# A recommendation tower on 8 cores: slab 1's pairwise products made by TensorE transposes, with the last blocks' rows and VectorE's opening order rearranged

### Which function is being tuned?

```python
e = stack([tbl_f[ids[:, f]] for f in range(32)], axis=1)      # (1024, 32 fields, 32 dims)
prev = e
for W in (filter_0, filter_1):                                # to 128 units each
    z = einsum('bhd,bmd->bhmd', e, prev).reshape(b, h * m, d)
    prev = relu(einsum('bpd,pn->bnd', z, W[0])); outs.append(prev)
z = concatenate(outs, axis=1).sum(-1)                         # (1024, 256)
h = concatenate([z, dense_ctx], axis=1)
h = relu(h @ W_top1 + b_top1); h = relu(h @ W_top2 + b_top2)
y = h @ W_top3
```

### Which lines change?

`EARLY` goes from 1 to 2, so slab 1 is made like slab 0, in full width and through the one bank `layer1_ps`: its five multiplications, transposes and copies stand two steps apart (multiplications one) among slab 0's steps. Last blocks are now made for slabs 2 and 3, 4 and 5, 6 and 7 at once (before: 1 and 2, 3 and 4, 5 and 6, and 7 alone), with the two slabs' rows interleaved in place of one behind the other. Slab 2's pairs stand at leads 42 to 29 in place of 36 to 28. VectorE opens with half 0's transposes and products, ahead of the folding of filter 0; the low parts of filter 1 come after both halves' products. GpSimd's gathers for slabs 1 and 2 wait for slightly later events, and PE has 48 warm-up transposes in place of 40.

```diff
-EARLY = 1
+EARLY = 2
-GATHER_AT = [0, 2, 4, 6]
+GATHER_AT = [1, 3, 5, 7]
...
 EARLY_LEAD = {
-    1: LEAD | NO_TURN | {"x0": [22], "pairs": [18, 16, 14, 12, 10], "last high": [9], "last low": [8],
-                         "layer 1": [14, 12, 10, 8, 6], "finish": [4], "low": [3], "sum": [-17]},
-    2: LEAD | NO_TURN | {"pairs": [36, 34, 32, 30, 28]},
+    1: LEAD | {"x0": [28], "multiply": [28, 27, 26, 25, 24], "copy": [26, 24, 22, 20, 18],
+               "transpose": [24, 22, 20, 18, 16], "layer 1": [14, 13, 12, 11, 10], "finish": [7], "low": [6],
+               "sum": [-17], "pairs": [], "last high": [], "last low": []},
+    EARLY: LEAD | {"pairs": [42, 39, 36, 33, 29], "last high": [27], "last low": [25],
+                   "multiply": [], "copy": [], "transpose": []},
 }
-WARM_UP = 40
+WARM_UP = 48
-W1_LOW = [2, 2, 5]
-W0_LAST_AT = 1
-W0_HIGH_AT, W0_LOW_AT = 4, 7
+W1_LOW = [2, 4]
+W0_LAST_AT = 3
+W0_HIGH_AT, W0_LOW_AT = 8, 17
...
-            block, which, m = np.unravel_index(np.arange(P), (P // FIELDS, TWO, LAST_FIELDS))
+            block, m, which = np.unravel_index(np.arange(P), (P // FIELDS, LAST_FIELDS, TWO))
...
-    return min(3 * SLAB_GATHERS + PACE * min(tile, TILES) + max(tile - TILES, 0), GATHERS)
+    return min((EARLY + 1) * SLAB_GATHERS + PACE * min(tile, TILES) + max(tile - TILES, 0), GATHERS)
...
-                                     fields(n, first, two, [row, LAST_FIELDS])).then_inc(last_loaded[n], 16)
+                                     fields(n, first, [row, LAST_FIELDS], two)).then_inc(last_loaded[n], 16)
...
             gather(SLAB_GATHERS)
-            pool.wait_ge(copied_vector, len(VECTOR_COPIES))
+            pool.wait_ge(multiplied, HALVES * CHUNKS)
             gather(SLAB_GATHERS + 1)
-            pool.wait_ge(multiplied, HALVES * CHUNKS)
+            pool.wait_ge(transposed, HALVES * CHUNKS)
             gather(SLAB_GATHERS + 2)
-            pool.wait_ge(transposed, HALVES * CHUNKS)
+            pool.wait_ge(layer1_done, HALVES)
             gather(SLAB_GATHERS + 3)
...
+            turn_half(0)
             dve.wait_ge(fold_loaded, 16 * 2)
...
-            lowered = 0
-            for half in range(HALVES):
-                for k in range(lowered, W1_LOW[half]):
-                    low_w1(k)
-                lowered = W1_LOW[half]
-                transpose_twice(0, half)
-                for t in range(CHUNKS):
-                    multiply_columns(0, half, t)
-                if half > 0:
-                    split_first(half - 1)
-                for t in VECTOR_COPIES:
-                    copy_first_pairs(half, t)
-            for k in range(lowered, W1_LOW[HALVES]):
+            copy_half(0)
+            turn_half(1)
+            for k in range(W1_LOW[0]):
                 low_w1(k)
-            split_first(HALVES - 1)
-            for k in range(W1_LOW[HALVES], TILE_STEPS):
+            copy_half(1)
+            split_first(0)
+            for k in range(W1_LOW[0], W1_LOW[1]):
+                low_w1(k)
+            split_first(1)
+            for k in range(W1_LOW[1], TILE_STEPS):
                 low_w1(k)
```

More of the change, by code:

```diff
@@ L106 @@
 }
-NO_TURN = {"multiply": [], "copy": [], "transpose": []}
 EARLY_LEAD = {
-    1: LEAD | NO_TURN | {"x0": [22], "pairs": [18, 16, 14, 12, 10], "last high": [9], "last low": [8],
-                         "layer 1": [14, 12, 10, 8, 6], "finish": [4], "low": [3], "sum": [-17]},
-    2: LEAD | NO_TURN | {"pairs": [36, 34, 32, 30, 28]},
+    1: LEAD | {"x0": [28], "multiply": [28, 27, 26, 25, 24], "copy": [26, 24, 22, 20, 18],
[3 more added lines that the diff above has]
+                   "multiply": [], "copy": [], "transpose": []},
 }
-LATER_LEAD = LEAD | NO_TURN
+LATER_LEAD = LEAD | {"multiply": [], "copy": [], "transpose": []}
 FIRST_SUM_AT = 9
@@ L588, in _ @@
                 pool.wait_ge(mix_done, step + 1)
-                gather(2 * SLAB_GATHERS + i)
+                gather(EARLY * SLAB_GATHERS + i)
             for tile in range(BY_DMA):
@@ L745, in multiply_pairs @@
                     dve.wait_ge(window_loaded[n], 16 * (FULL + 1))
-                    wait(dve, layer1_done, cur1_before(n - 1))
+                    dve.wait_ge(layer1_done, cur1_before(n - 1))
                 if i < FULL:
@@ L833, in fold_last, with turn_half, copy_half @@
                                         ALU.add).then_inc(last_folded, 1)
+            def turn_half(half):
+                transpose_twice(0, half)
+                for t in range(CHUNKS):
+                    multiply_columns(0, half, t)
+            def copy_half(half):
+                for t in VECTOR_COPIES:
+                    copy_first_pairs(half, t)
+            turn_half(0)
             dve.wait_ge(fold_loaded, 16 * 2)
@@ L1079 @@
         "folds": folds[:, :, 0:FULL],
-        "tails": folds[0:LAST_FIELDS, :, FULL],
+        "tails": folds[0:TWO * LAST_FIELDS:TWO, :, FULL],
         "last_folds": folds[:, :, FULL:],
```

### What does the profiler show before the change?

The page is one execution under the profiler, slowest core; times in us unless marked ns, Lnnn a source line. Parts: engine busy times, 40 slices in busy tenths (PEclk is TensorE's granted clock), DMA queues, the critical chain, the costliest instruction groups (busy, mean ns, idle before and its releaser), DMA issues.

```text
span 262.8 us, 3834 instructions; the slowest of 8 cores (259.6 to 262.8 us)
## 1 busy us (share of the span) xinstructions
PE 235.4 (90%) x991; PEld 180.4 (69%) x991; DVE 189.6 (72%) x591; ACT 173.9 (66%) x603; POOL 164.9 (63%) x177
## 2 busy tenths in 40 slices
PE   7499959269999799989999859989998999999996
PEld 7377836157778577867778537867786768888875
DVE  0568966067858996698669398798669965778951
ACT  1258815049579865995689266986599668988622
POOL 5255627065885689959884657665755775669760
PEclk9979979858999999999999999999999999999999
DMA  4571656657455955684657955784444444444300
GB/s 117 134 213 30 181 131 131 201 113 212 79 104 116 271 113 97 148 215 80 110 99 189 275 118 97 164 230 107 97 80 80 84 80 80 81 82 90 70 0 3
DMA packets 14608, 32.19 MB, mean 123 GB/s; under 512 B 2121, under 2 KB 4458, under 8 KB 14586
## 3 DMA queue, kind: packets, MB, share of 16 engines
q0 software_dynamic: 5344, 16.26, 33.8%
q1 hardware_dynamic: 9242, 15.69, 19.4%
HBM read 15.29 MB, written 0.92 MB: 62 GB/s over the span
## 4 chain that ended last, share of the span: by engine, by line
PE 41%; DMA 21%; DVE 14%; issue 8%; POOL 7%; ACT 4%; SPq 4%; POOLq 1%; DVEq 0%
DVE prod L799 10%; PE mix L965 10%; PE mix L967 9%; PE mix L966 9%; DMA window_last<-fields_scratch 9%; PE layer_ps L944 6%; DMA fields_scratch<-land 5%; ACT prod L623 4%; SPq L465 3%; DMA land<-in_table,idx 2%; DMA tails<-in_tails 2%; DMA prod<-prod 2%; POOL part L550 2%; POOL land L500 1%; PE mix L916 1%
## 5 line engine op out<-in xcount | busy, mean ns | idle before, releaser
L623 ACT ACTIVATE prod<-mix,x 128x128 f32<-128x128 f32 x492 | 136.4, 385 | 34.8 <-PE mix L967 33.3
L799 DVE SCALAR_TENSOR_TENSOR prod<-mix,x,prod 128x128 f32<-128x128 f32 x404 | 111.1, 342 | 32.0 <-ACT prod L623 15.9
L965 PE MATMUL mix<-w_hi,cur_hi 128*128 128x512 f32 x256 | 114.6, 448 | 9.2 <-DVE prod L799 8.8
L966 PE MATMUL mix<-w_lo,cur_hi 128*128 128x512 f32 x256 | 101.4, 396 | 0.0
L967 PE MATMUL mix<-w_hi,cur_lo 128*128 128x512 f32 x256 | 101.2, 395 | 0.0
L965 PEld LDWEIGHTS mix<-w_hi,cur_hi 128*128 128x128 f32 x256 | 49.1, 192 | 28.9 <-DVE prod L799 13.0
L541 POOL DMA_DIRECT2D prod<-prod x30 | 27.7, 924 | 55.6 <-DVE prod L799 42.4
L966 PEld LDWEIGHTS mix<-w_lo,cur_hi 128*128 128x128 f32 x256 | 49.0, 191 | 15.9 <-issue 7.0
L967 PEld LDWEIGHTS mix<-w_hi,cur_lo 128*128 128x128 f32 x256 | 48.7, 190 | 10.8
L550 POOL TENSOR_TENSOR part<-prod 128x512 f32<-128x512 f32 x30 | 47.0, 1568 | 6.5 <-DMA prod<-prod 6.5
L500 POOL DMA_INDIRECT land<-in_table,idx x32 | 34.3, 1072 | 16.4 <-DVE turning L737 6.1
(11 more groups left out here) (72 smaller groups left out, 118.8 us busy)
## 6 DMA issues: line engine op xcount, KB each, us to landing
prod<-prod POOLq DMA_DIRECT2D x30, 512.0 KB, 5.1
window<-fields_scratch SPq DMA_DIRECT2D x28, 256.0 KB, 5.0
prod<-in_w SPq DMA_DIRECT2D x4, 512.0 KB, 4.9
base<-fields_scratch SPq DMA_DIRECT2D x7, 256.0 KB, 4.1
top<-in_top SPq DMA_DIRECT2D x2, 512.0 KB, 10.1
fields_scratch<-land SPq DMA_DIRECT2D x14, 64.0 KB
base_last<-fields_scratch SPq DMA_DIRECT2D x12, 64.0 KB
window_last<-fields_scratch SPq DMA_DIRECT2D x12, 64.0 KB
```

What stands on the lines that cost most here:

```text
L623: op = nc.scalar.activation(prod[:, tile % PROD_TILES, i, cols], mix[(n * STEPS + s) % MIX_BANKS][:, cols], ACT.Copy, scale=scale_of(n, j, h))
L799: nc.vector.scalar_tensor_tensor(so_far, mix[(n * STEPS + s) % MIX_BANKS][:, cols], scale_of(n, j, h), so_far, ALU.mult, ALU.add).then_inc ...
L965: nc.tensor.matmul(bank[:], hi, w1_hi[:, cols], start=True, stop=False)
L966: nc.tensor.matmul(bank[:], hi, w1_lo[:, cols], start=False, stop=False)
```

### How fast was the old version?

| | |
|---|---|
| time, median of 3 runs | 264.11 us (263.96 to 264.35) |
| profiled execution, its own time | 265.13 us |
| its span, slowest core | 262.8 us |
| busy: PE, weight loads, VectorE, ScalarE, GpSimd | 235.4, 180.4, 189.6, 173.9, 164.9 us |
| PE idle before L947 (last block's matmul), for VectorE's L760, 0 to 80 us | 7.5 us, once |
| PE idle before L944, for VectorE's L748, same stretch | 2.8 us, once |
| granted PE clock, 46 to 55 us; 55 to 60; 60 to 65 | 0.73; 0.50; 0.95 |

### What was expected?

The prediction took DMA through scratch as slab 0's bound before; after it, ScalarE about 31 us and VectorE about 32, with coupling 33, 8 less than before. So 264.1 - 8 = 256 us, range 251 to 260.5.

### Did it help?

The kernel now needs 5.3% less time.

The changed kernel takes 250.67 us (median of 4 runs, 249.58 to 250.88) against 264.23 us for the kernel before beside it: ratio 0.9472, 95% interval 0.9433 to 0.951.

The account below looks back on a forecast made before the run.

Parts of the forecast that it names:

- The bound in slab 0: Slab 0's 32 mixing steps, 41.2 us before, were said to be bound by the DMA chain, not by arithmetic.
- the round trip by scratch: In slab 0: slab 2's fields written to scratch (7.62 us), last block's windows read back (9.42 us), slab 1's layer 1 waiting.
- slab 0's length: Slab 0's mixing steps after the change: 33 us with some coupling between the engines, 8 less than before.
- the opening's 0.5 us: At the start, VectorE's first transposes no longer stand behind the fold loads; this may give another 0.5 us.
- The copies out of PSUM: In slab 0, five copies added to ScalarE's work, about 0.6 us each.
- Later slabs: After slab 0: paced as before, with one last block fewer (slab 7's own), worth little.
- 1 to 4 us of stall: Slab 2's last block needs slab 3 by step 35, near 55 us; 1 to 4 us may return, the range's upper part.
- the prediction's way to a slower time: Five copies halt three engines in layer 1; slab 3's late windows move the stall whole to slab 2: 266 us; slower 0.06.
- The clock: In slab 0 before the change: granted clock 0.73 from 46 to 55 us and 0.50 from 55 to 60.

### Why was the prediction right in its direction and wrong in its size?

**The main cause of the 13.6 us is the order of the last blocks' rows in their transfers.** In the kernel before, the transfer that fills 32 partitions of a last block ran over two slabs in its outermost dimension and 16 fields inside; in the changed kernel the 16 fields are outermost. That part alone, put into the kernel before, took it from 264.5 to 254.7 us, and taken out of the changed kernel it cost 9.8 us (250.7 to 260.5). With the old order the rows landed 9.4 us after their last issue in the kernel before and 11.4 us in the changed kernel with the rows put back; with the new one a read lands after 3.3 to 4.1. In the kernel before, the mean busy share of the 16 DMA engines was 0.13 from 43.5 to 44.0 us, when little but these reads was moving, and their packets moved two at a time; in the new order up to about 16 did. So it was a matter of spreading. By the Trainium skill, "DMA: Bandwidth & Descriptors", section "Why a DMA increments its semaphore by 16 and not by 1", the number of DMA engines for a transfer issued from SyncE is the largest one up to 16 that divides the slowest dimension of both sides. By that rule it would be 2 engines before (2 slabs against 32 partitions) and 16 after (16 fields against 32), and the traces agree with both, by two packets at a time and by up to about 16. Which engines took part was not read.

**The rest of the change, slab 1's transposes on chip and VectorE's new opening above all, gives the other 4 us.** It is 264.5 to 260.5 us with the old order of rows, 254.7 to 250.7 with the new one: the two parts add up. By the median core's span VectorE's opening is worth 1.65 us in the changed kernel and 3.2 in the kernel before, which leaves about 2 us for the transposes with all that goes along with them (other leads, gathers and pairs of slabs, not tried one by one).

**The bound in slab 0: right as an observation, wrong in its reason.** The prediction said that slab 0 waits for DMA, for slab 1's last block, and that this wait of 7.5 us goes. It does, and putting such a wait back into the changed kernel (10.5 us of PE idle) brought the time back to 263.6 us. But the prediction put the wait down to the round trip by scratch and priced only its removal. With the wait for the scratch taken away (slab 1's rows read from fixed places of the table instead) and the rows' order kept, PE still waited 6.1 us and the kernel took 262.8 us; with the order changed too, it took 249.8, with no transposes for slab 1 at all.

**The failed step that put the time outside the range is slab 0's length, 33 us in the sum, with the opening's 0.5 us beside it.** The prediction took a product step at four times the mean of one piece (4 x 385 ns and 4 x 342 ns), and so had ScalarE and VectorE at 31 and 32 us; it had no sum for PE. Four pieces take 1.15 and 1.13 us together, since they overlap; ScalarE and VectorE were busy 22.7 and 24.4 us, PE 29.2, and slab 0 took 30.7, with PE as the bound. That is 2.3 us of the miss. The copies out of PSUM, at 0.6 us each, were right (598 ns). The opening came to 2.9 us between the two slowest cores, 1.65 to 3.2 by the spans when changed alone, which is 1 to 3 us more. Later slabs were forecast to be unchanged; they gave 0.7 us. In the kernel before, VectorE waited 4.8 us there for last blocks, in the changed kernel 0.3, and PE had most of that covered.

**That no stall came back was luck.** The prediction said that slab 2's last block now needs slab 3's fields in scratch near 55 us, that most of the slack holds, and that 1 to 4 us of stall may come back; its sum has no term for the rows' order. The slack holds only because the transfer became short. With the old order, VectorE waited 7.4 us for slab 2's last block up to 62 us and the kernel took 260.5 us: the stall moves by one slab, and of slab 0's gain most is given back. That is what the prediction's way to a slower time described, though it stopped short of being slower. The interleaving stood in the diff and wasn't priced.

**The clock** was named but not priced: keeping PE busy through the waits of the kernel before gave 1.5 us by the spans, with the waits still there.

### What carries over to other kernels?

When a wait ends on a DMA, look at the DMA share during the wait, where little else is moving, before pricing the dependence: a share of two sixteenths can mean that the transfer is spread over two engines, and swapping two of its dimensions may then be worth more than a redesign around it (here 9.8 us against 4). A reordering of dimensions in a transfer can change its speed and needs a term in the sum. Add up every engine of the stretch, also the one that waited before. And cost a run of like instructions by the stretch that they take together in the timeline (1.15 us for four), not by the mean of one times their number (1.54).

### What did the runs show of the hardware that was not expected?

The same six reads of 64 KB landed 9.4 to 11.4 us after the last issue with two slabs outermost, and one took 3.3 to 4.1 us from issue to landing with 16 fields outermost. The slow ones moved 49 GB/s (43.5 to 44.0 us, the DMA share at 0.13), while other stretches of the same kernel reach over 300 GB/s. And with PE kept waiting 10.5 us in the changed kernel, the time rose by 13.0 us: the granted clock was 0.55 for the 5 us from 55 us on, in which PE was busy again.
